# Node update of a two-level graph network: another order of steps on TensorE, ScalarE and VectorE

### What is the reference?

```python
# one message-passing layer
agg = segment_sum(relu([x[src], x[dst]] @ W1 + b1) @ W2 + b2, dst) + the same for the reverse direction
h = relu([agg, x] @ upd_W1 + upd_b1)
x = layernorm(x + (x + h @ upd_W2 + upd_b2))
# three attention layers follow
for i in range(3):
    h = x @ W[i]; scores = (h * att_src[i]).sum(-1), (h * att_dst[i]).sum(-1)
    x = softmax over the edges of each dst, times h[src], summed, mean of 4 heads, skip connection
out = layernorm(...)
```

### Which lines change?

Three lists are put in another order; no computation is added or removed.

TensorE: the degrees of block j are turned right after its sums, ahead of `hidden(j-1)`; `messages(j)` comes ahead of `turn_new(j-2)`. ScalarE: the degrees are copied right after the sums, and the aggregate is copied ahead of the turned rows. VectorE: the scores of a block are copied one step later, after `begin`.

```diff
-                def messages(j, slot):
+                def turn_degrees(j, slot):
                     pe.wait_ge(q.degrees_ready, 2 * (j + 1))
                     if begun(j - 1):
                         pe.wait_ge(q.deg_copied, j)
                     for c in range(4):
                         mm = nc.tensor.transpose(p_deg[0:2, c * P:(c + 1) * P], degrees[:, slot % 2, c, :], s.ident[:, :])
                     mm.then_inc(q.deg_turned, 1)
+
+                def messages(j):
                     pe.wait_ge(q.copied, 2 * j + 2)
...
                     if live(j):
                         turn_sums(j, slot)
+                        turn_degrees(j, slot)
                     if live(j - 1):
                         hidden(j - 1)
+                    if live(j):
+                        messages(j)
                     if live(j - 2):
                         turn_new(j - 2, (slot - 2) % RING)
-                    if live(j):
-                        messages(j, slot)
                     if live(j - 1):
                         output(j - 1)
...
                             nc.scalar.copy(to[:, :], bank[:, :]).then_inc(q.copied, 1)
+                        act.wait_ge(q.deg_turned, j + 1)
+                        nc.scalar.copy(deg_t[:, :], p_deg[0:2, :]).then_inc(q.deg_copied, 1)
                     if live(j - 2):
                         deviation(nc, s, q, act, moments, rstd, j - 2, slot % 2, moment_steps)
...
                             nc.scalar.activation(hid_t[:, m, :], hid_sum[:, m, :], ACT.Relu).then_inc(q.hid_copied, 1)
+                    if live(j):
+                        act.wait_ge(q.agg_ready, j + 1)
+                        if begun(j - 1):
+                            act.wait_ge(q.hid_ready, 2 * j)
+                        nc.scalar.copy(agg_t[:, :], p_agg[:, :]).then_inc(q.agg_copied, 1)
                     if live(j - 2):
                         n, place = j - 2, (slot - 2) % RING
                         act.wait_ge(q.rows_turned, n + 1)
...
                         nc.scalar.copy(new_t[:, place, :], p_tail[:, :]).then_inc(q.rows_copied, 1)
-                    if live(j):
-                        act.wait_ge(q.deg_turned, j + 1)
-                        nc.scalar.copy(deg_t[:, :], p_deg[0:2, :]).then_inc(q.deg_copied, 1)
-                        act.wait_ge(q.agg_ready, j + 1)
-                        if begun(j - 1):
-                            act.wait_ge(q.hid_ready, 2 * j)
-                        nc.scalar.copy(agg_t[:, :], p_agg[:, :]).then_inc(q.agg_copied, 1)
...
                     if live(j):
                         begin(j, slot)
+                    if live(j - 3):
+                        n, place = j - 3, (slot - 3) % RING
+                        dve.wait_ge(q.scored, n + 1)
+                        v.tensor_copy(new[:, place, :, D:RW], p_tail[:, 0:32].rearrange("p (c k) -> p c k", c=4)
+                                      ).then_inc(q.scores_kept, 1)
                     if live(j - 2):
                         finish(j - 2, (slot - 2) % RING)
                     if live(j - 1):
                         add_before(j - 1, (slot - 1) % RING)
                         total_and_moments(j - 1, (slot - 1) % 2)
-                    if live(j - 2):
-                        n, place = j - 2, (slot - 2) % RING
-                        dve.wait_ge(q.scored, n + 1)
-                        v.tensor_copy(new[:, place, :, D:RW], p_tail[:, 0:32].rearrange("p (c k) -> p c k", c=4)
-                                      ).then_inc(q.scores_kept, 1)
...
-                sweep(dve, step, 2)
+                sweep(dve, step, 3)
```

### What did one profiled run look like?

The page is one execution under the profiler, slowest core; times in us unless marked ns, Lnnn a source line. Parts: engine busy times, 40 slices in busy tenths (PEclk is TensorE's granted clock), DMA queues, the critical chain, the costliest instruction groups (busy, mean ns, idle before and its releaser), DMA issues. The chain is left out here.

```text
span 7114.8 us, 108993 instructions
## 1 busy us (share of the span) xinstructions
PE 5152.0 (72%) x20523; PEld 2953.9 (42%) x20523; DVE 4194.7 (59%) x11543; ACT 2411.2 (34%) x5720; POOL 4695.9 (66%) x4342
## 2 busy tenths in 40 slices
PE   1656555555558898886772999788479977755998
PEld 1434343344335555554441444344234433332443
DVE  2444444444435555554556888433678867778998
ACT  0222222222223333333441222355222237752443
POOL 1777777777756666666771777777257777742666
PEclk8888888888879989998996999899789989987999
DMA  7444444444446666657992566698356669953665
GB/s 200 96 99 100 100 99 96 96 102 96 102 115 186 174 172 176 176 150 242 295 294 92 167 188 194 219 293 279 129 149 186 193 191 296 289 188 105 173 183 149
DMA packets 841567, 1214.26 MB, mean 171 GB/s; under 512 B 180826, under 2 KB 382528, under 8 KB 840153
## 3 DMA queue, kind: packets, MB, share of 16 engines
q1 hardware_dynamic: 516927, 677.56, 31.9%
q0 software_dynamic: 181984, 248.06, 16.8%
q10 hardware_dynamic: 142560, 287.61, 10.7%
HBM read 702.24 MB, written 558.34 MB: 177 GB/s over the span
## 5 line engine op out<-in xcount | busy, mean ns | idle before, releaser
L1756 POOL DMA_INDIRECT src_rows_g<-x_rows,gidx_g x1176 | 1218.7, 1036 | 412.5 <-issue 349.6
L2260 POOL DMA_INDIRECT x_rows<-rows_n,sidx_n x784 | 897.7, 1145 | 576.6 <-ACT node_scores L2342 334.2
L2293 PE MATMUL p_sum_n<-scaled_n,gat_f 128*128 128x512 f32 x2352 | 1083.4, 603 | 0.0
L768 POOL DMA_INDIRECT sums_out<-rev_rows,ridx x392 | 641.4, 1636 | 236.6 <-issue 144.7
L2381 DVE TENSOR_TENSOR scaled_n<-difference_n,p_wide_n 128x512 f32<-128x512 f32 x1176 | 727.5, 680 | 42.6 <-DMA difference_n<-differences 25.2
L2260 POOL DMA_INDIRECT out<-normal_n,sidx_n x392 | 385.4, 983 | 399.4 <-ACT normal_n L1639 301.7
L2293 PEld LDWEIGHTS p_sum_n<-scaled_n,gat_f 128*128 128x128 f32 x2352 | 433.0, 191 | 518.9 <-issue 512.0
L1951 DVE TENSOR_TENSOR difference_g<-dst_t_g,p_src_g 128x512 f32<-128x512 f32 x294 | 202.1, 687 | 631.7 <-DMA differences<-difference_g 589.9
L1419 POOL DMA_INDIRECT sums_in<-new_rows,places x392 | 396.5, 1012 | 262.4 <-DVE places L1575 131.7
L969 DVE TENSOR_TENSOR hidden<-hid,b_edge 128x256 f32<-128x256 f32 x392 | 166.5, 425 | 670.9 <-PE hid L861 670.9
L2332 ACT ACTIVATE new_t_n<-sums_t_n,bias_cols 128x512 f32<-128x512 f32 x294 | 212.1, 721 | 1000.2 <-DVE sums_t_n L2409 1000.2
(11 more groups left out here) (345 smaller groups left out, 10862.2 us busy)
## 6 DMA issues: line engine op xcount, KB each, us to landing
alone_in_g<-x_first_t SPq DMA_DIRECT2D x294, 256.0 KB
differences<-difference_g ACTq DMA_DIRECT2D x294, 256.0 KB
difference_n<-differences SPq DMA_DIRECT2D x294, 256.0 KB
x_rows<-alone_rows_g ACTq DMA_DIRECT2D x196, 272.0 KB
hidden_before_t<-hid_cols SPq DMA_DIRECT2D x98, 512.0 KB
hidden_before<-hidden_before_t SPq DMA_DIRECT2D x98, 512.0 KB
own_parts<-own_part_g ACTq DMA_DIRECT2D x196, 256.0 KB
ends_t_n<-own_parts SPq DMA_DIRECT2D x196, 256.0 KB
```

What stands on the lines that cost most here:

```text
L768: pool.indirect_dma_start(sums_out[:, :], bass.IndirectOffsetOnAxis(ap=ridx[:, half, k:k + 1], axis=0), rev_rows[:, half, k, :], None, com ...
L1756: pool.indirect_dma_start(rows[:, slot, c, :], None, x_rows[:, :], bass.IndirectOffsetOnAxis(ap=gidx[:, slot, c:c + 1], axis=0)).then_inc( ...
L2260: pool.indirect_dma_start(table[:, :], bass.IndirectOffsetOnAxis(ap=sidx[:, slot, c:c + 1], axis=0), normal[:, slot, c, :] if last else ro ...
L2293: mm = nc.tensor.matmul(p_sum[place][:, :], s.gat_f[:, layer, h * D:(h + 1) * D], scaled[:, place, h, :], start=h == 0 and not last, stop= ...
```

### What were the times without the change?

| | before |
|---|---|
| median of 3 runs | 7093.98 us (7059.9 to 7100.3) |
| profiled execution, its time | 7116.5 us |
| profiled execution, its span | 7114.8 us |
| PE busy over the span | 5152.0 us (72%) |
| DVE busy | 4194.7 us (59%) |
| ACT busy | 2411.2 us (34%) |
| POOL busy | 4695.9 us (66%) |
| first and last start of the gather of this stage (L1409) | 2058.9 and 3158.3 us |
| first and last start of the scatter of this stage (L1419) | 2100.0 and 3214.6 us |

### What was predicted before the run?

TensorE, nearest to a bound before, was to fall to about 10.0 us a block (9.3 + 0.65), with GpSimd's 10.3 us becoming the floor. A gain of 0.75 us times 98 blocks, 74 us, gave 7020 us, range 6975 to 7075.

### What happened to the run time?

Faster: a run takes 1.4% less time than it did.

The changed kernel takes 6995.81 us (median of 4 runs, 6975.88 to 7004.9); the kernel before takes 7093.06 us (4 runs). The ratio is 0.9863, with a 95% interval from 0.9841 to 0.9885: faster by 97 us, or 1.4%. The profiled execution has a span of 6995.3 us, beside 7114.8 us.

What follows compares the result with a forecast made beforehand.

Steps and rivals of the forecast that it cites:

- The removed waits: TensorE's two waits in the node update, for normalised rows (1.0 us a block) and degrees on ScalarE (0.7), both go.
- The added wait: TensorE's degree turn, now ahead of hidden, waits for VectorE's degrees: about 0.65 us at full clock, nothing at the lower.
- The new bound: In the node update, TensorE takes about 10.0 us a block; GpSimd's eight calls, 10.3 us, become the floor.
- The sum: Node update gains 0.9 us a block at full clock, about 0.8 at 0.86; taken as 0.75 times 98 blocks, 74 us.
- The way to a slower kernel: Deviation waits on ScalarE for the degree copy; block grows some 0.5 us, kernel about 7145 us (over 1% slower: chance 0.05).

### Why was the prediction right, and which of its terms were off?

The forecast was 7020 us (6975 to 7075), faster by 74 us; 6995.8 us were measured, faster by 97 us.

**Main cause.** In the kernel before, TensorE stood still twice in the loop that leads from one output product to the next: about 1.0 us a block until VectorE had normalised the rows that it was to turn, and about 0.7 us until ScalarE had copied the degrees. Now the messages, whose inputs are there, are multiplied while VectorE normalises, and the degrees are copied before anyone needs them. Both waits are gone from the trace, and at full clock a block takes 10.41 us instead of 11.36 us (from start to start of the total rows). With the turn of the older rows put back ahead of the messages, and its copy on ScalarE ahead of the copy of the aggregate, the first of the waits came back (0.46 us a block) and the kernel took 7070 us, a ratio of 0.9938 to the kernel before instead of 0.9863. So the order of messages and turn, with that of the two copies on ScalarE that follow them, gives 0.75%, about 53 us, and the early degrees, with the late copy of the scores, 0.62%, about 44 us. With the scores alone copied at their old place the ratio was 0.9857: that part of the change gives nothing measurable.

**The removed waits: right.** The forecast named these two, with 1.0 and 0.7 us a block. Those are averages over a stretch that holds both clocks; at full clock, from 2700 to 3000 us, they were 32.6 and 19.6 us over 26.4 blocks, 1.23 and 0.74 us. That is all of TensorE's standstill there, 1.98 us, and 1.03 us are left after the change: 0.95 us gained a block.

**The added wait: right in place, too small in size.** The degree turn, now ahead of the hidden product, was to wait 0.65 us for VectorE. It waits 1.04 us (80.2 us over 77 blocks). The forecast read its 0.65 us from one block, and the program's loops take four blocks to a turn: the four wait 1.47, 0.91, 1.01 and 0.78 us on average. The block that was read is the last of a turn, which came out at 0.75 us where nothing disturbs it. The first is where a turn of the loop begins, and VectorE stands 0.44 us there before it starts on the degrees. The trace of before already had the difference: from 2726 to 2762 us the degrees were ready 0.83, 0.93, 0.74 and 1.38 us after TensorE had turned the sums, 0.97 us on average, where the one block gave 0.73 us. Copies held up by GpSimd, told of below, play a small part: in the kernel with the turn of the older rows put back, 9 copies took over 0.2 us instead of 49, and the wait was 1.00 us (72.1 us over 72 blocks), only 0.04 us less.

**The new bound: nearly the right height, by luck, and the wrong engine.** The forecast added up 10.0 us for TensorE and its new wait, and took GpSimd with 8 times 1.29 us, 10.3 us, as the floor that would stop the block. The block did stop at 10.4 us. But with one of GpSimd's eight calls left out of each block (the rows of that scatter are then not written), the kernel took 7006 us (ratio 0.9853), GpSimd stood still 1.7 us a block, and TensorE waited for the degrees as before. What binds is TensorE's own sum, 9.37 us busy and 1.03 us of waiting: the added wait was put 0.4 us too low, and the true sum happens to lie where the floor of GpSimd was drawn. The floor is real, only it is the second limit: with the degrees turned behind the hidden product the wait for them vanished, and TensorE waited for the gathered rows instead (46.3 us in 29 waits), at an unchanged time (7003 us, ratio 0.9851). Only both edits together gave 6922.7 us, ratio 0.9739, with TensorE busy 293 us of 300.

**The sum: too cautious.** From 0.9 us a block at full clock the forecast went down to 0.75 us, partly because the gain was to be smaller where the clock is low. At full clock the two traces give 11.36 - 10.41 = 0.95 us, 93 us over 98 blocks, close to the 97 us of the medians; so the 0.9 us was nearly right and the step down from it was not needed. The two profiled executions give more for the stage, 111 us. Part of the difference is a stretch of the kernel before at a lower granted clock, a mix of the levels of 1.2 and 2.4 GHz, of which these are two windows of 50 us (the granted clock is the third number from the end):

```profile
2400.00:2450.00 50.00, 45.03 (x204) 28.95 (x202) 24.76 (x88) 17.72 (x35) 33.30 (x35) 0.86 0.62 172
2500.00:2550.00 50.00, 45.83 (x213) 30.91 (x213) 26.18 (x93) 16.43 (x32) 33.45 (x34) 0.84 0.59 166
```

There, from 2405.09 to 2691.18 us, 24 blocks took 11.92 us each, 0.56 us more than at full clock, about 13 us in all. In the profile after the clock stayed at 0.97 to 1.00 in every 50 us from 2100 to 3050 us, so what the change is worth at the lower clock was not measured. There is one trace of the kernel before, so whether its other executions had such a stretch, and whether the change has to do with it, stays open.

**The way to a slower kernel: there, but with slack to spare.** It was feared that the deviation, now behind the copy of the degrees on ScalarE, would delay normalisation, addition and output. VectorE does wait 0.78 us a block for it. TensorE is busy with hidden, messages and turn meanwhile, and it never waits for the activations from 2200 to 3000 us. But there is little slack: in one block they end only 0.13 us before output starts (2615.89 and 2616.02).

### What carries over to other kernels?

When an engine runs a fixed list and stands still for an older block's result, put work of the newer block whose inputs are ready in front of it; take the size from the row that shows the wait, and then look for the wait that the new order makes. When a loop and an engine that only has to keep up come out within a few per cent of each other, as 10.0 and 10.3 us did in the forecast, the sums can't tell which one binds: take some work from one of them, then from the other, then from both. If neither alone moves the time and both do, as here (0.9851, 0.9853 and 0.9739), there are two limits, and the next change has to lower both. And when a loop of the program takes several blocks to a turn, read a wait from all of them before it goes into a sum: here one block gave 0.65 us and the average over all was 1.04 us.

### What was not expected of the hardware?

Small copies on VectorE that start in the second half of a GpSimd call are held until the call ends. Rows of the two degree copies, of the kernel before:

```profile
L1562 DVE COPY degrees<-ins x98: 158/163/261, 2068.7 to 3181.4; 128x4 f32<-128x4 f32 x98
L1563 DVE COPY degrees<-outs x98: 157/161/194, 2068.7 to 3181.5; 128x4 f32<-128x4 f32 x98
```

and of the kernel after:

```profile
L1565 DVE COPY degrees<-ins x98: 134/164/415, 2063.3 to 3065.6; 128x4 f32<-128x4 f32 x98
...
L1566 DVE COPY degrees<-outs x98: 154/163/409, 2063.3 to 3065.7; 128x4 f32<-128x4 f32 x98
```

The medians are the same, the longest are 0.4 us instead of 0.2 to 0.26 us. Counted over the trace, 49 of the 196 copies of the kernel after take over 0.2 us (3 before), and all 49 end within 0.02 us of the end of a call of GpSimd; in one block a call that starts at 2609.45 ends at 2610.42, and so do both copies. Being inside a call is not enough: 174 of the 196 copies start while a call runs. All 49 start 0.54 to 0.77 us after the start of a gather's call; the 97 that start in the first 0.53 us of a call take 0.2 us or less, as do all that start outside a call. Before, only 21 of the 196 copies started while a call ran. The Trainium skill, GPSIMD Engine Reference, section Specifications, says that GpSimd's SBUF interfaces are shared with VectorE and that VectorE's instructions in a 2-port mode contend for them. The ends that fall together fit that, but no run here changed the form of the copy, so it is not shown that this is the reason, nor why only the later part of a call holds a copy up.

It hardly touched the time. In the kernel with the turn of the older rows back ahead of the messages only 9 copies took over 0.2 us, yet TensorE still waited 1.00 us a block for the degrees instead of 1.04.
